# Second attention: projecting and splitting queries and keys inside the block of the attention, one batch at a time

### What is the reference?

```python
def _L1_attn_ref(x, Wqkv, bqkv, Wr, br):          # x: (2, 1024, 128)
    b, s, d = x.shape; h = 16; hd = 8; w = 128; scale = math.sqrt(d / h)
    qkv = (x @ Wqkv.T + bqkv).reshape(b, s, h, 3 * hd)
    q, k, v = jnp.split(qkv, 3, axis=-1)
    q = q.transpose(0, 2, 1, 3); k = k.transpose(0, 2, 1, 3); v = v.transpose(0, 2, 1, 3)
    content = jnp.einsum('bhik,bhjk->bhij', q, k) / scale
    idx = jnp.arange(s)
    offsets = jnp.clip(idx[None, :] - idx[:, None], -w, w) + w
    rp = jnp.einsum('bhik,rk->bhir', q, Wr) + br
    pos = jnp.take_along_axis(rp, jnp.broadcast_to(offsets, (b, h, s, s)), axis=-1)
    attn = jax.nn.softmax(content + pos, axis=-1)
    out = jnp.einsum('bhij,bhjk->bhik', attn, v)
    return out.transpose(0, 2, 1, 3).reshape(b, s, d)
...
h = _layernorm(x) * (1 + ca) + sa
x = x + ga * _L1_attn_ref(h, L1_attn_Wqkv, L1_attn_bqkv, L1_attn_Wr, L1_attn_br)
h = _layernorm(x) * (1 + cb) + sb
x = x + gb * _L1_ffn_ref(h, ...)
```

### Which lines change?

`relative_parts` is gone, and its work stands in the block of `relative_attention`. Queries and keys are projected, scaled, split and stored batch by batch, in operations of half the width. The first batch comes first, its queries ahead of most key parts; its queries are stored and loaded before all key parts are. The second batch's nine parts are taken by ScalarE between the relative copies of heads 0 and 1, and stored by SyncE after the relative rows of head 1. All subtractions run on VectorE (two of them ran on GpSimd), the value bias is added by VectorE with the copy out of PSUM (it was a matmul of one row), and the constant rows are written by GpSimd (ScalarE before). The buffers of the parts share memory with the band and the probabilities.

```diff
-def relative_parts(nc, core, T, A, dram, v, wstack):
...
-        band = sb("band", [P, NSL, NT_B, 3 * P])
         NPB = 4
-        probT = sb("probT", [P, NPB, SEQ])
+        BAND = NT_B * 3 * P
+        store = sb("band", [P, NSL * BAND])
+        band = store[:, :].rearrange("p (s t r) -> p s t r", s=NSL, t=NT_B)
+        PART = 3 * NP3 * SEQ // 2
+        part = [store[:, at:at + PART].bitcast(BF16).rearrange("p (a k t) -> p a k t", a=3, k=NP3)
+                for at in (0, NSL * BAND - PART)]
+        scaled = store[:, PART:PART + TOK]
+        work = sb("probT", [P, 3 * TOK])
+        full = work[:, :].rearrange("p (a t) -> p a t", a=3)
+        probT = work[:, 0:NPB * SEQ].rearrange("p (n t) -> p n t", n=NPB)
+        w, cols, bv = sb("w", [P, 3, D]), sb("cols", [P, 4]), sb("bv", [P, D])
+        table, brow, edge = sb("table", [HD + 1, NREL]), sb("brow", [1, 2]), sb("edge", [HD + 1, 1])
+        tpart, bpart = sb("tpart", [HD + 1, NP3, NREL], BF16), sb("bpart", [1, NP3, 2], BF16)
+        consts = sb("consts", [1, 3, NP3, SEQ], BF16)
+        w_loaded, t_loaded, c_loaded = sem("w_loaded"), sem("t_loaded"), sem("c_loaded")
+        projected, k_scaled, full_ready = sem("projected"), [sem(f"scaled{b}") for b in range(NB)], [sem(f"full{b}") for b in range(NB)]
+        parted, rest = [sem(f"parted{b}") for b in range(NB)], [sem(f"rest{b}") for b in range(NB)]
+        q_stored, k_stored, late_stored = sem("q_stored"), sem("k_stored"), sem("late_stored")
+        tstep, ones_set, v_ready, v_copied = sem("tstep"), sem("ones_set"), sem("v"), sem("v_copied")
+        ones_stored, consts_stored, table_stored, w_stacked = sem("ones_stored"), sem("consts_stored"), sem("table_stored"), sem("w_stacked")
+        PARTED = [(Q_, 0), (KL_, 0), (Q_, 1), (KR_, 0), (Q_, 2), (KL_, 1), (KR_, 1), (KL_, 2), (KR_, 2)]
+        REST = [(Q_, 0), (Q_, 1), (KL_, 0), (KR_, 0), (KL_, 1), (KR_, 1)]
+        part_no = {use: i + 1 for i, use in enumerate(PARTED)}
+        rest_no = {use: i + 1 for i, use in enumerate(REST)}
+        own_batch = [slice(b * SEQ, (b + 1) * SEQ) for b in range(NB)]
...
+            def store_part(b, a, k, stored):
+                sp.wait_ge(parted[b], part_no[a, k])
+                sp.dma_start(dram["qk"][a, k, b], part[b][:, a, k, :]).then_inc(stored, 16)
             def load_q(g):
+                if g == H1:
+                    sp.wait_ge(late_stored, 16 * len(PARTED))
...
+            sp.dma_start(w[:, :, :], A["wqkv1"]).then_inc(w_loaded, 16)
+            sp.dma_start(table[:, :], A["table"]).then_inc(t_loaded, 16)
+            sp.dma_start(brow[:, :], A["brow"]).then_inc(t_loaded, 16)
+            sp.dma_start(edge[:, :], A["table_edge"]).then_inc(t_loaded, 16)
+            sp.dma_start(cols[:, :], A["cols1"]).then_inc(c_loaded, 16)
+            sp.dma_start(bv[:, :], A["bv1"].broadcast_to([P, D])).then_inc(c_loaded, 16)
+            sp.wait_ge(ones_stored, 16)
             sp.dma_start(stack[Q_][BIAS_ROWS, :, :], dram["const"][ONES].unsqueeze(1).broadcast_to([NP3, NQ, SEQ]))\
               .then_inc(q_rows_set, 16)
+            store_part(0, Q_, 0, q_stored)
+            store_part(0, KL_, 0, k_stored)
+            store_part(0, Q_, 1, q_stored)
+            store_part(0, KR_, 0, k_stored)
+            store_part(0, Q_, 2, q_stored)
+            sp.wait_ge(q_stored, 16 * NP3)
             load_q(0)
             load_q(1)
+            store_part(0, KL_, 1, k_stored)
+            store_part(0, KR_, 1, k_stored)
+            store_part(0, KL_, 2, k_stored)
+            store_part(0, KR_, 2, k_stored)
             load_q(2)
+            sp.wait_ge(consts_stored, 16)
             for a in (KL_, KR_):
                 const = dram["const"][(ONES, LEFT, RIGHT)[a]]
                 sp.dma_start(stack[a][BIAS_ROWS, :, :], const.unsqueeze(1).broadcast_to([NP3, NSL, SEQ])).then_inc(rows_set, 16)
                   .then_inc(rows_set, 16)
             store_rel(0, 0)
             store_rel(0, 1)
+            sp.wait_ge(k_stored, 16 * 2 * NP3)
             load_keys(0)
             load_band(0, 0, 2)
             load_band(0, 1, 2)
...
             store_rel(1, 1)
             load_q(3)
+            for a, k in PARTED:
+                store_part(1, a, k, late_stored)
+            sp.wait_ge(full_ready[1], 3)
             load_band(1, 0, 4)
             load_band(1, 1, 4)
             load_keys(1)
...
+            sp.wait_ge(late_stored, 16 * len(PARTED))
             load_band(2, 0, 6)
...
+            pool.memset(consts[:, ONES, :, :], 1.0).then_inc(ones_set, 1)
+            pool.wait_ge(ones_set, 1)
+            pool.dma_start(dram["const"][ONES].rearrange("k t -> (k t)").unsqueeze(0), consts[:, ONES, :, :].rearrange("o k t -> o (k t)"))\
+                .then_inc(ones_stored, 16)
...
+            pool.wait_ge(tstep, 11)
+            pool.dma_start(dram["table"].rearrange("k r n -> r k n"), tpart[:, :, :]).then_inc(table_stored, 16)
+            for c in (LEFT, RIGHT):
+                pool.tensor_copy(consts[:, c, :, :], bpart[:, :, c:c + 1].broadcast_to([1, NP3, SEQ])).then_inc(ones_set, 1)
+            pool.wait_ge(table_stored, 16)
+            for k in range(NP3):
+                pool.dma_start(wstack[k * NP3 * HD:(k + 1) * NP3 * HD, :], dram["table"][:, 0:HD, :]).then_inc(w_stacked, 16)
+            pool.dma_start(wstack[BIAS_ROWS, :], dram["table"][:, HD:HD + 1, :]).then_inc(w_stacked, 16)
+            pool.wait_ge(ones_set, 3)
+            pool.dma_start(dram["const"][LEFT:RIGHT + 1].rearrange("c k t -> (c k t)").unsqueeze(0),
+                           consts[:, LEFT:RIGHT + 1, :, :].rearrange("o c k t -> o (c k t)")).then_inc(consts_stored, 16)
+            pool.wait_ge(v_copied, NCH)
...
+            pe.wait_ge(w_loaded, 16)
+            for b in range(NB):
+                for j in range(2):
+                    for c in range(2):
+                        mm = pe.matmul(ps[:, 4 * j + 2 * b + c, :], w[:, j, :], h[:, chunk(2 * b + c)], start=True, stop=True)
+                    mm.then_inc(projected, 1)
+            for b in range(NB):
+                pe.wait_ge(full_ready[b], 1)
+                for t in range(b * NT_B, (b + 1) * NT_B):
+                    mm = pe.matmul(ps[:, t // 4, (t % 4) * P:(t % 4 + 1) * P], h[:, t * P:(t + 1) * P], w[:, 2, :],
+                                   start=True, stop=True)
+                    if t % 4 == 3:
+                        mm.then_inc(v_ready, 1)
             pe.wait_ge(fold_set, 1)
             pe.wait_ge(q_rows_set, 16)
+            pe.wait_ge(w_stacked, 64)
+            pe.wait_ge(v_copied, NCH)
+            pe.wait_ge(k_scaled[1], 1)
             for g in range(2):
                 for k in range(NT_B):
                     relative(g, k)
...
+            def take_part(b, a, k):
+                if k:
+                    act.wait_ge(rest[b], rest_no[a, k - 1])
+                else:
+                    act.wait_ge(full_ready[b], a + 1)
+                act.activation(part[b][:, a, k, :], full[:, a, own_batch[b]], ACT.Copy).then_inc(parted[b], 1)
+            for a, k in PARTED:
+                take_part(0, a, k)
             act.sem_inc(rel_copied, 1)
...
-            for g in range(2):
-                for k in range(NT_B):
-                    copy_rel(g, k, g)
+            for k in range(NT_B):
+                copy_rel(0, k, 0)
+            for a, k in PARTED:
+                take_part(1, a, k)
+            for k in range(NT_B):
+                copy_rel(1, k, 1)
             for k in range(NT_B):
                 copy_rel(2, k, 0)
...
+            def take_q(b):
+                dve.wait_ge(projected, 2 * b + 1)
+                dve.tensor_scalar(banks(full[:, Q_, own_batch[b]]), ps[:, 2 * b:2 * b + 2, :], cols[:, 0:1], None, ALU.add)\
+                   .then_inc(full_ready[b], 1)
+            def take_k(b):
+                dve.wait_ge(projected, 2 * b + 2)
+                dve.tensor_scalar(banks(scaled[:, own_batch[b]]), ps[:, 4 + 2 * b:6 + 2 * b, :], cols[:, 1:2], HD ** -0.5, ALU.add, ALU.mult)\
+                   .then_inc(k_scaled[b], 1)
+            def shift_k(b, a):
+                dve.wait_ge(k_scaled[b], 1)
+                dve.tensor_scalar(full[:, a, own_batch[b]], scaled[:, own_batch[b]], cols[:, a + 1:a + 2], None, ALU.add)\
+                   .then_inc(full_ready[b], 1)
+            def leave_rest(b, a, k):
+                t = full[:, a, own_batch[b]]
+                dve.wait_ge(parted[b], part_no[a, k])
+                dve.tensor_tensor(t, t, part[b][:, a, k, :], ALU.subtract).then_inc(rest[b], 1)
+            def take_v(c):
+                b, o = divmod(c, 2)
+                dve.wait_ge(v_ready, c + 1)
+                dve.tensor_tensor(v[:, 4 * o:4 * o + 4, b * H1:(b + 1) * H1, :].rearrange("p t g d -> p t (g d)"),
+                                  ps[:, c, :].rearrange("p (t x) -> p t x", t=4),
+                                  bv[:, :].unsqueeze(1).broadcast_to([P, 4, D]), ALU.add).then_inc(v_copied, 1)
```

(38 more changed lines are left out.)

### What did one profiled run look like?

The page is one execution under the profiler, slowest core; times in us unless marked ns, Lnnn a source line. Parts: engine busy times, 40 slices in busy tenths (PEclk is TensorE's granted clock), DMA queues, the critical chain, the costliest instruction groups (busy, mean ns, idle before and its releaser), DMA issues. The chain is left out here.

```text
span 1597.5 us, 23787 instructions
## 1 busy us (share of the span) xinstructions
PE 1382.8 (87%) x7959; PEld 782.3 (49%) x7959; DVE 1100.1 (69%) x1952; ACT 963.5 (60%) x1785; POOL 610.9 (38%) x526
## 2 busy tenths in 40 slices
PE   6868889859888859999976499999999999998597
PEld 5334444325444435555554145445445455544596
DVE  1799999589999646566636477777677677771433
ACT  3877777687777325555535156666666566654253
POOL 1288886159888111000003233333333333320263
PEclk8869999969999979999996579999999899998698
DMA  2055552025555010000003665665655555630574
GB/s 61 7 179 189 184 192 99 17 101 202 184 186 175 1 30 1 1 1 1 1 6 124 193 206 164 191 192 170 188 182 163 187 180 174 192 96 1 151 216 148
DMA packets 121861, 197.18 MB, mean 123 GB/s; under 512 B 16180, under 2 KB 91170, under 8 KB 121613
## 3 DMA queue, kind: packets, MB, share of 16 engines
q1 hardware_dynamic: 120077, 192.57, 37.5%
q0 software_dynamic: 1664, 3.09, 0.9%
HBM read 152.93 MB, written 42.30 MB: 122 GB/s over the span
## 5 line engine op out<-in xcount | busy, mean ns | idle before, releaser
L1680 ACT ACTIVATE l_probT<-ps 128x1024 f32<-128x1024 f32 x256 | 260.5, 1020 | 112.3 <-PE ps L1573 111.0
L390 POOL TENSOR_TENSOR m_flat<-m_du,m_brow 128x1024 f32<-128x1024 f32 x128 | 302.4, 2373 | 47.8 <-DVE m_hs L710 44.2
L710 DVE TENSOR_TENSOR_SCAN m_hs<-ps,m_flat 128x1024 f32<-128x1024 f32 x128 | 291.5, 2278 | 0.0
L1483 POOL TENSOR_TENSOR l_band<-l_band,l_rel 128x512 f32<-128x512 f32 x64 | 67.0, 1047 | 354.7 <-DMA l_band<-rel_rows 354.7
L1719 DVE TENSOR_REDUCE l_seen<-ps 128x1 f32<-128x128 f32 (+2 forms) x192 | 119.5, 622 | 106.2 <-PE ps L1544 106.2
L620 ACT ACTIVATE ps<-m_delta,m_rate 128x1024 f32<-128x1024 f32 x128 | 143.2, 1120 | 79.0 <-DVE m_hs L710 78.5
L1721 DVE TENSOR_REDUCE l_seen<-ps 128x1 f32<-128x768 f32 (+2 forms) x192 | 118.5, 617 | 55.4 <-PE ps L1544 28.0
L630 ACT ACTIVATE m_turned<-ps,m_c_cols 128x128 f32<-128x128 f32 x512 | 144.0, 362 | 13.3 <-PE ps L481 12.8
L493 PE MATMUL ps<-m_work,ident 128*128 128x512 f32 x256 | 145.4, 650 | 0.0
L1584 PE MATMUL ps<-l_probT,l_vhead 128*32 128x512 f32 x1024 | 138.7, 614 | 5.1 <-ACT l_probT L1680 1.3
L1725 DVE CUSTOM_DVE_ANT_0 l_junk<-ps,l_band 128x384 f32<-128x384 f32 (+1 forms) x256 | 131.5, 514 | 0.0
(11 more groups left out here) (285 smaller groups left out, 2582.7 us busy)
## 6 DMA issues: line engine op xcount, KB each, us to landing
m_brow<-b_rows SPq DMA_DIRECT2D x128, 512.0 KB, 3.7
l_band<-rel_rows SPq DMA_DIRECT2D x64, 768.0 KB, 5.7
rel_rows<-l_rel SPq DMA_DIRECT2D x64, 514.0 KB, 6.6
e_w<-in_w SPq DMA_DIRECT2D x23, 512.0 KB, 4.9
qk_parts<-p_part SPq DMA_DIRECT2D x9, 512.0 KB, 2.7
l_qs<-qk_parts SPq DMA_DIRECT2D x96, 48.0 KB
l_kl<-qk_parts SPq DMA_DIRECT2D x96, 48.0 KB
l_kr<-qk_parts SPq DMA_DIRECT2D x96, 48.0 KB
```

The costliest lines, as they stand in the source:

```text
L390: pool.tensor_tensor(drive[:, g % RING, :], du[:, m, b * SEQ:(b + 1) * SEQ], brow[:, g % RING, :], ALU.mult)\
L710: dve.tensor_tensor_scan(hs[:, g % 3, :], ps[:, pair:pair + 2, :].rearrange("p a t -> p (a t)"), drive[:, g % RING, :], 0.0, ALU.mult, ALU ...
L1680: act.activation(probT[:, t % NPB, :].rearrange("p (c t) -> p c t", t=CH), ps[:, bank:bank + 2, :], ACT.Exp)\
```

### How fast was the old version?

| | before |
|---|---|
| median of three runs | 1586.0 us (1583.68 to 1588.01) |
| profiled execution, time / span | 1599.26 us / 1597.5 us |
| PE busy | 1382.8 us (87%) |
| VectorE (DVE) busy | 1100.1 us (69%) |
| ScalarE (ACT) busy | 963.5 us (60%) |
| GpSimd (POOL) busy | 610.9 us (38%) |
| mean granted TensorE clock | 0.917 |
| DMA | 197.18 MB, mean 123 GB/s |

### Did it help?

Change in run time: -0.84%.

The kernel after takes 1575.83 us (median of four runs, 1574.06 to 1577.64), beside 1586.23 us of the kernel before (four runs): a ratio of 0.9916, 95% interval 0.9893 to 0.9939, or 13 us (10 to 17 us) gained. The two medians by themselves are 10.4 us apart, which lies within that interval. The profiled execution has a span of 1574.0 us.

The account below looks back on a forecast made before the run. The prediction took a chain from projection to maxima, not an engine, to bound the stretch before the first heads, with PE binding later. 17 us gained minus 2 us given back made 15 us: 1571 us, range 1563 to 1580 us.

Parts of the forecast that it names:

- The sum: Whole block: 17 us earlier first relative store minus 2 us given back, 15 us gained, 1571 us predicted.
- The chain named: Last layer norm to first heads: project, split, store, load, relative scores, band, maxima set the time, no engine.
- The relative scores: Head 0: queries split and stored by about 853 us, loaded by 858 us; scores start about 21 us earlier.
- The estimates by half rows: Operations ahead of head 0: times taken from halved rows, such as half of 1.91 us for each late part.
- The first relative store: Head 0: SyncE issues key stores, a query load and constant rows first; store at about 866 us, 17 us earlier.
- maxima: 882 us forecast: Head 0: the 16.2 us behind the first relative store stay, so maxima come at about 882 us.
- The late parts on ScalarE: Behind head 0's relative copies: nine parts cost ACT about 9 us, ending near 873 us within the wait for maxima.
- What is given back: Second head's band: nine late stores, 2.36 MB, on DMA engines already 0.67 busy, cost an estimated 2 us.

### Why the prediction of the time was right, and which of its terms missed

**Main cause.** Head 0's queries no longer wait until every part of queries and keys is stored. They are loaded, and head 0's relative scores computed (24.6 us from the block's start, 43.9 us before), while VectorE and ScalarE still split the rest. This was shown by putting the wait back: with all eighteen stores ahead of the query loads, and the second batch's parts ahead of head 0, the kernel took 0.9979 of the time before (0.9958 to 1.0) and the second head's output came 126.1 us after the block's start, against 127.5 us before and 117.0 us with the same order but the queries loaded early. Taking the second batch's parts out of the way of head 0 gave the last 2.1 us, to 114.8 us. So of the 12.7 us between the two profiles at this step, taken in this order, 1.4 us come from the single block with its halved operations and new division of work, 9.1 us from early queries, 2.1 us from the late second batch (rounded each). The last two are two ways to the same end and share 11.3 us; taken in the other order the late second batch would get more, since a wait for the first batch's nine stores alone would put head 0's relative scores at about 34.5 us, an estimate, and not at 44.6 us. That kernel was not run. The measured gain is 13 us (10 to 17 us), or 10.4 us by the two medians.

**The sum.** The prediction subtracted 2 us given back from 17 us gained and came to 15 us and 1571 us. At the second head's output the profiles show 16.3 us gained at the first maxima and 3.6 us of it given back, 12.7 us; the kernel took 1575.83 us.

**The chain named was the right one.** The prediction said that no engine but a chain of project, split, store, load, relative scores, band, maxima sets this stretch, and that the heads behind it stay bound by PE. Undisturbed heads follow each other after 16.13 us in both profiles. What the second head gained is not lost again: the last head's output is 20.9 us earlier from the block's start, the 12.7 us and 8.2 us more, which are pauses for small loads and drops of the clock and are not shown to be the change's.

**The relative scores: 21 us earlier forecast, 19.2 us measured.** The estimates by half rows were a tenth short for the operations themselves (1.28 us for queries against half of 2.35 us, 1.06 us for a part against half of 1.91 us). Missed was that the constant rows, now written by GpSimd, run beside VectorE's first shift and subtraction: these took 1.35 and 3.76 us, and 0.75 and 1.22 us with the constant rows on ScalarE, where the relative scores came 1.5 us and every step from the first relative store on 2 us earlier. The kernel before paid for the same thing in another place: there two subtractions ran on GpSimd, and VectorE's shift beside the first took 5.10 us, where the next shift of that shape took 1.27 us. The change removed these and brought in the smaller delay.

**The first relative store: 866 us forecast, 866.99 us measured; maxima: 882 us forecast, 883.04 us measured.** The stretch between the two, 16.2 us before, was taken over unchanged and is 16.05 us after. From the block's start both come 16.2 to 16.3 us earlier, where 17 us were forecast. What the prediction said of the store, that SyncE's own list ahead of it sets it, is what the trace shows: head 0's relative copies were through at 865.17 us, SyncE issued the constant rows until 866.94 us, and the store followed at 866.99 us. So the store did not wait for the relative scores.

**The late parts on ScalarE: free, as forecast.** They ended at 875.41 us and not near 873 us. Taken behind the second head's copies instead, no step moved by more than 0.5 us.

**What is given back: 2 us forecast, 4.3 us measured at the second head's maxima.** This is the term that was sized wrongly. The prediction added 2.36 MB to a stretch with a DMA share of 0.67, as if the load were even. But the nine stores are issued back to back from 880.30 to 885.57 us, between the second head's relative rows and its band, and from 883 to 893 us the engines are full: 392 GB/s. The second head's band, which the prediction named, was trimmed 4.1 us later behind the first maxima than before, and its keys, small loads that stand behind all this, came 4.3 us later. The keys were the last, in both kernels: they ended PE's 10.76 us of idle time (6.49 us before). With the stores behind the keys the maxima came 4.9 us earlier and the band was trimmed 4.8 us earlier. That was no way to a gain, though: the row of head 0's maxima and head 2's band then came too late, and the second head's output came 1.4 us later than in the changed kernel. With the row's load moved ahead as well the first head's output came 2.6 us earlier and the second's 4.9 us later, since PE paused for 2.80 us for the next row and went on at a granted clock of 0.50. In none of the places tried did the second head's output come earlier than where the change has the late stores.

Part of the 4.3 us came back behind these maxima, by a term that the prediction does not have. Between the first exponential and the first head's output lie 18.7 us before and 17.9 us after. The granted clock rises from 0.50 to 1.00 in this stretch, 9.1 us behind the first exponential before and 7.4 us after. In all eight profiles the two go together: 17.3 us where the clock rose 6.0 us behind the exponential, 18.7 us where it rose 9.1 us behind. This 0.8 us is also more than half of the 1.4 us of the single block: at the first exponential these are 0.6 us. No run moved the rise alone.

**What the prediction did not say.** It named the halved operations first and gave no share to each part of the change; with the wait for the stores put back the halved operations and all else that is new were worth 1.4 us. Reading the first head alone, one would credit the late second batch with 7.6 us, since that much is lost at the first maximum with the second batch ahead; 5.5 us of it come back by the second head's output, 5.0 of them at its maxima, since its band and keys are then not held up.

### What carries over to other kernels?

Where a stage hands its results on through DRAM to a pipeline, ask which of them the first item of the pipeline needs, store those first, and start it while the rest is computed: that was 9 of 12.7 us here, and deferring the other half of the work, added to it, only 2 us more. Where two changes remove the same wait, measure each with and without the other before splitting the gain between them. A gain at the first item is to be followed to the second and third, where deferred stores come back as late loads; and a mean DMA share of a stretch is no measure of what a burst in it delays. When two profiles differ by more than the medians do (23.5 and 10.4 us here), compare them from the start of the changed stage, and look for single periods of the loop that are longer than the rest.

### What did the runs show of the hardware?

- VectorE beside GpSimd. In the kernel after GpSimd copies two rows of 1x3072, the first from 843.20 to 845.93 us and the second until 849.08 us. VectorE's shift of 128x1024 started at 845.13 us took 1.35 us, and the subtraction behind it 3.76 us, until 850.17 us; they are otherwise 0.74 and 1.22 us. In the two kernels in which the shift started behind the second copy (844.45 and 844.46 us, against 844.34 and 844.31 us) it took 3.17 and 3.13 us and the subtraction 1.21 us: whichever stands there ends only when GpSimd is through. The keys' taking out of PSUM, at 843.81 us beside the first copy, took its usual 1.28 us. The Trainium skill's page "SBUF — State Buffer", section "SBUF: two separate sides", says that these two engines share one pair of ports, and that of a GpSimd instruction and a VectorE instruction that needs the pair (one in a two-port mode, or one with two SBUF inputs beside a GpSimd instruction that reads SBUF) whichever starts first holds it for its whole instruction, while the other blocks. By that rule the subtraction, with two SBUF inputs, would wait for the second copy, and the trace agrees (3.76 us). The kernel before shows it with both instructions at full size:

```profile
849.21 4.05 POOL L1215 TENSOR_TENSOR p_full<-p_full,p_part 128x2048 f32<-128x2048 f32 x1 [6.17 <-ACT p_part L1247]
...
849.25 5.10 DVE L1277 TENSOR_SCALAR p_full<-p_scaled,p_cols 128x2048 f32<-128x2048 f32 x1
...
854.27 1.27 DVE L1278 TENSOR_SCALAR p_full<-p_scaled,p_cols 128x2048 f32<-128x2048 f32 x1
```

- A small load that comes late can cost PE about three times the pause. Each head's row of maxima, 6 KB, is loaded just ahead of its use. Where PE paused 1.26, 2.42 and 2.12 us for it (at 1130, 1269 and 1200 us of the two profiles), and 2.80 us in the kernel with the row's load moved, the granted clock fell from 1.00 to 0.50 at the end of the pause or within 2 us behind it, and the head took 20.7 to 23.6 us and not 16.1 us. The length of the pause alone does not tell: in the eight profiles 1.15, 1.24 and 1.26 us had a drop behind them, and 1.12, 1.24, 1.39, 1.44 and 1.56 us had none, with heads of 17.3 to 17.7 us. One such drop, 4 to 7 us, is a third to over half of this change's gain, and each profile has one or two.
